# Layer 1 self-attention in a six-stage decoder kernel: probabilities left unnormalised, sums taken from a column of ones beside the values, division after the values' product

## What was changed

The exponentials are no longer summed, inverted or scaled: `sums`, the reciprocal per head and the 32 operations of GpSimd on the probabilities go, and the transposes wait for the exponentials themselves. The padding of the values is set to one in place of zero, so that row 8 of each head's 32 rows of the product is the sum of its exponentials. After each group of four heads the product (copied out as before) is transposed back to tokens by two transposes; VectorE inverts the sums and multiplies; at the end two transposes, a copy by ScalarE and two matmuls with the unspread output weights take the place of the eight matmuls. One of the two sets of query tiles is cleared ahead of the layer norm's power, the other set and the values' padding after the queries are picked. The keys of the first group are projected and prepared ahead of its queries. The number of filler matmuls (`keep_busy`) at one place is 2 in place of 3. The output weights are loaded with one transfer in place of four, and their clearing in stage 1 goes.

```diff
--- before.py
+++ after.py
@@ -83,7 +83,7 @@
         self.shared_down = sb(ctx, "f0_shared_down", [IN0, P])
 
         self.qkv1 = sb(ctx, "a1_wqkv", [P, 3 * P])
-        self.wo1 = sb(ctx, "a1_wo", [P, H1 // 4, P])
+        self.wo1 = sb(ctx, "a1_wo", [P, P])
         self.bo1 = sb(ctx, "a1_bo", [P, P])
         self.position = sb(ctx, "query_position", [P, NQ])
 
@@ -211,11 +211,6 @@
         self.vpad = sb("vpad", [KC, heads, 32])
         self.cmask = None if shared_by_heads else sb("cmask", [P, KC], BF16)
         self.mraw = sb("mraw", [P, NQ, KC], I32) if shared_by_heads else None
-
-
-def spread_heads(w, hd):
-
-    return w.rearrange("(g j e) n -> j e g n", j=4, e=hd)
 
 
 def preloads(k):
@@ -241,7 +236,7 @@
               (k.shared_gate[:], d["shared_gate_T"]), (k.shared_down[:], d["shared_down_T"]),
               (k.qkv1[:], d["L1_attn_w_qkv"]), (k.bo1[:], d["L1_attn_b_out"].partition_broadcast(P)),
               (k.position[:], d["query_position"])]
-    loads += [(k.wo1[32 * j:32 * j + HD1, :, :], spread_heads(d["L1_attn_w_out"], HD1)[j]) for j in range(4)]
+    loads += [(k.wo1[:], d["L1_attn_w_out"])]
     loads += [(k.gate1[:], d["L1_ffn_gate_w"]), (k.bias1[:], d["dense_1_b_T"]), (k.bias2[:], d["L1_ffn_dense_2_b"])]
     return loads
 
@@ -646,8 +641,7 @@
 
                 v.memset(k.cross[1].bcol[:], 0.0)
                 v.memset(k.cross[1].brow[:, 0, :], 0.0)
-                v.memset(k.nothing[:], 0.0)
-                v.memset(k.wo1[:], 0.0).then_inc(k.cleared, 1)
+                v.memset(k.nothing[:], 0.0).then_inc(k.cleared, 1)
                 v.wait_ge(s["x_in"], 16)
                 layernorm_vector(k, v, k.x, twice=True)
 
@@ -1700,19 +1694,24 @@
         ks = [sb(f"ks{r}", [P, S], F32R) for r in range(2)]
         sc = [sb(f"sc{r}", [P, S]) for r in range(4)]
         nmax = sb("nmax", [P, RPROB, NQ])
-        sums = sb("sums", [P, RPROB, NQ])
-        rsum = sb("rsum", [P, RPROB, NQ])
+        rsum = sb("rsum", [P, G, NQ, 4])
         prob = sb("prob", [P, RPROB, NQ, S])
         pt = [[sb(f"pt{r}{j}", [P, sum(EVAC)]) for j in range(4)] for r in range(2)]
         oT = sb("oT", [P, G, SQ])
+        osc = sb("osc", [P, NQ, H1, HD1])
+        oscT = sb("oscT", [P, SQ])
         early = sb("early", [P, 1])
-        names = ("vpad_zero q_zero picked zq_picked zTr zqTr zT_out zqT_out q_done k_done qhi_ready khi_ready qk_ready v_done "
-                 "v_out score tile_scored exp_done rs_ready prob_ready ptr pt_a pt_v pv o_out y_done")
+        names = ("vpad_set q_zero picked zq_picked zTr zqTr zT_out zqT_out q_done k_done qhi_ready khi_ready qk_ready v_done "
+                 "v_out score tile_scored exp_done ptr pt_a pt_v pv o_out turned o_scaled oscTr osc_out y_done")
         s = {n: k.sem("a1_" + n) for n in names.split()}
         ps = k.ps
 
         def key_bank(g):
             return TB if g else OB
+
+        def by_token():
+
+            return ps[:, TB, 0:SQ].rearrange("p (t j c) -> p t j c", t=NQ, c=32)
 
         def transposed_bank(h, n):
 
@@ -1735,24 +1734,22 @@
 
             @block.gpsimd
             def _(pool):
-                layernorm_pool(k, pool)
-                for r in range(2):
+                def clear_queries(r):
                     for j in range(4):
                         pool.memset(qz[r][j][:].bitcast(F32), 0.0).then_inc(s["q_zero"], 1)
-                pool.memset(vpad[:].rearrange("p t h e -> p (t h e)"), 0.0).then_inc(s["vpad_zero"], 1)
-                for h in range(H1):
-
-                    pool.wait_ge(s["rs_ready"], h + 1)
-                    for i in range(NQ):
-                        last = pool.tensor_scalar(prob[:, h % RPROB, i, 0:KEYS[i]], prob[:, h % RPROB, i, 0:KEYS[i]],
-                                                  rsum[:, h % RPROB, i:i + 1], 0.0, ALU.mult, ALU.add)
-                    last.then_inc(s["prob_ready"], 1)
+
+                clear_queries(0)
+                layernorm_pool(k, pool)
+
+                pool.wait_ge(s["zq_picked"], 2)
+                clear_queries(1)
+                pool.memset(vpad[:].rearrange("p t h e -> p (t h e)"), 1.0).then_inc(s["vpad_set"], 1)
 
             @block.vector
             def _(v):
                 layernorm_vector(k, v, k.x)
 
-                step = chain(v, s["picked"])
+                step = inverted = chain(v, s["picked"])
                 for src, dst in ((k.z, k.zq), (k.x, k.xq)):
                     for i, (even, odd) in enumerate((FIRST, SECOND)):
                         last = v.tensor_scalar(dst[:, i, :], src[:, even, :], pick[:, i, 0:1], None, ALU.mult)
@@ -1762,12 +1759,12 @@
                     if src is k.z:
                         last.then_inc(s["zq_picked"], 1)
                 step(last)
-                v.tensor_tensor(k.xq[:], k.xq[:], k.bo1[:].unsqueeze(1).to_broadcast([P, NQ, P]), ALU.add)
-                v.wait_ge(s["q_zero"], 8)
+                v.tensor_tensor(k.xq[:], k.xq[:], k.bo1[:].unsqueeze(1).to_broadcast([P, NQ, P]), ALU.add).then_inc(s["zq_picked"], 1)
 
                 def prepare_q(g, j):
                     r, rows = g % 2, slice(32 * j, 32 * j + 32)
                     if j == 0:
+                        v.wait_ge(s["q_zero"], 4 if g == 0 else 8)
                         v.wait_ge(s["qhi_ready"], g + 1)
                     last = v.scalar_tensor_tensor(qz[r][j][rows, :], qhi[rows, :].bitcast(F32), sel[0][rows, 0:1],
                                                   ps[rows, TB, 0:SQ], ALU.mult, ALU.add)
@@ -1789,9 +1786,11 @@
                                            mask[:, i, 0:KEYS[i]], -1.0, 3.0e38, ALU.add, ALU.min,
                                            nmax[:, h % RPROB, i:i + 1]).then_inc(s["tile_scored"], 1)
 
-                def invert(h):
-                    v.wait_ge(s["exp_done"], h * NQ + NQ)
-                    v.reciprocal(rsum[:, h % RPROB, :], sums[:, h % RPROB, :]).then_inc(s["rs_ready"], 1)
+                def scale_values(g):
+                    v.wait_ge(s["turned"], g + 1)
+                    inverted(v.reciprocal(rsum[:, g, :, :], by_token()[:, :, :, HD1]))
+                    v.tensor_tensor(osc[:, :, 4 * g:4 * g + 4, :], by_token()[:, :, :, 0:HD1],
+                                    rsum[:, g, :, :].unsqueeze(3).to_broadcast([P, NQ, 4, HD1]), ALU.mult).then_inc(s["o_scaled"], 1)
 
                 def evacuate(h):
                     v.wait_ge(s["ptr"], 2 * h + 2)
@@ -1799,21 +1798,18 @@
                         v.wait_ge(s["pv"], h // 4 - 1)
                     v.tensor_copy(pt[h // 4 % 2][h % 4][:, EVAC[0]:], transposed_bank(h, 1)).then_inc(s["pt_v"], 1)
 
+                prepare_k(0)
                 for j in range(4):
                     prepare_q(0, j)
-                prepare_k(0)
                 for h in range(AHEAD):
                     for i in range(NQ):
                         score(h, i)
-                invert(0)
                 for j in range(4):
                     prepare_q(1, j)
                 for h in range(H1):
                     for i in range(NQ):
                         if h + AHEAD < H1:
                             score(h + AHEAD, i)
-                        if i == 0 and h + 1 < H1:
-                            invert(h + 1)
                         if i == 0 and with_keys(h - 1):
                             prepare_k(with_keys(h - 1))
                     for j in range(4):
@@ -1821,8 +1817,11 @@
                             evacuate(h)
                         if with_queries(h):
                             prepare_q(with_queries(h), j)
+                    if h % 4 == 2 and h > 2:
+                        scale_values(h // 4 - 1)
+                scale_values(G - 1)
                 v.wait_ge(s["y_done"], 1)
-                v.tensor_tensor(k.xq[:], k.xq[:], ps[:, SB:SB + NQ, 0:P], ALU.add)
+                v.tensor_tensor(k.xq[:], k.xq[:], ps[:, SB + 1, 0:SQ].rearrange("p (t n) -> p t n", n=P), ALU.add)
 
             @block.scalar
             def _(act):
@@ -1841,7 +1840,7 @@
 
                         act.wait_ge(s["ptr"], 2 * (h - RPROB + 1))
                     act.activation(prob[:, h % RPROB, i, 0:KEYS[i]], sc[u % 4][:, 0:KEYS[i]], ACT.Exp, scale=-1.0,
-                                   bias=nmax[:, h % RPROB, i:i + 1], accum_out=sums[:, h % RPROB, i:i + 1]).then_inc(s["exp_done"], 1)
+                                   bias=nmax[:, h % RPROB, i:i + 1]).then_inc(s["exp_done"], 1)
 
                 def evacuate(h):
                     act.wait_ge(s["ptr"], 2 * h + 1)
@@ -1859,10 +1858,10 @@
                 act.activation(zT[:], k.bank(OB), ACT.Copy).then_inc(s["zT_out"], 1)
                 act.wait_ge(s["zqTr"], 1)
                 act.activation(zqT[:], ps[:, TB, 0:SQ], ACT.Copy).then_inc(s["zqT_out"], 1)
+                prepare_k(0)
                 prepare_q(0)
-                prepare_k(0)
                 act.wait_ge(s["v_done"], 1)
-                act.wait_ge(s["vpad_zero"], 1)
```

(34 more changed lines are left out.)

## What the kernel has to compute

```python
def _L1_attn_ref(x, w_qkv, w_out, b_out):        # x here is the normalised residual
    h, Hd = 16, 8
    qkv = jnp.einsum('btd,de->bte', x, w_qkv).reshape(B, T, 3, h, Hd)
    q, k, v = (jnp.transpose(qkv[:, :, n], (0, 2, 1, 3)) for n in range(3))
    logits = jnp.einsum('bhqd,bhkd->bhqk', q, k) * scale          # scale = 1/sqrt(8)
    logits = logits + (1.0 - mask)[None, None, :, :] * big_neg
    attn = jax.nn.softmax(logits, axis=-1)
    out = jnp.einsum('bhqk,bhkd->bhqd', attn, v)
    out = jnp.transpose(out, (0, 2, 1, 3)).reshape(B, T, D)
    return jnp.einsum('btd,de->bte', out, w_out) + b_out

x = x + _L1_attn_ref(_layernorm(x, axis=-1), L1_attn_w_qkv, L1_attn_w_out, L1_attn_b_out)
```

## Baseline

| | |
|---|---|
| time, median of 3 runs | 419.57 us (418.92 to 419.72) |
| profiled execution, its own time | 420.56 us |
| profiled execution, span of the slowest core (core 2) | 418.9 us (other cores 413.3 to 416.8) |
| mean granted TensorE clock of core 2 | 0.936 of full speed |
| busy in the span: PE / DVE / ACT / POOL | 369.5 / 276.0 / 268.4 / 238.9 us |
| this stage, window 310 to 350 us: PE / DVE / ACT / POOL busy | 30.35 / 30.13 / 31.21 / 18.09 us of 40 |

### Its profile

One profiled execution on the slowest core, in us unless ns is written; L12 is line 12 of the kernel. 1 busy time (PEld: TensorE's weight loads), 2 busy tenths in 40 slices (PEclk: granted clock), 3 DMA queues, 4 the chain that ended last, 5 costly groups with the idle time before them and its releaser, 6 DMA issues. The chain is left out here.

```text
span 418.9 us, 6828 instructions; the slowest of 8 cores (413.3 to 418.9 us)
## 1 busy us (share of the span) xinstructions
PE 369.5 (88%) x2149; PEld 250.1 (60%) x2149; DVE 276.0 (66%) x716; ACT 268.4 (64%) x599; POOL 238.9 (57%) x302
## 2 busy tenths in 40 slices
PE   8978799999889878999999999998767877787995
PEld 3756556565764636767777777754345555454695
DVE  4886777886326558599776666782777773644765
ACT  3896768876103727998888988761257874572552
POOL 4402988765108732589988888794413442781343
PEclk9996999999987969999999999999688899998599
DMA  7720000000000031522233221100710000000000
GB/s 156 144 52 2 1 2 2 1 2 0 2 0 2 2 96 52 155 77 75 77 100 103 66 86 52 50 27 0 226 75 1 3 0 2 2 2 0 1 2 13
DMA packets 28516, 17.87 MB, mean 43 GB/s; under 512 B 3576, under 2 KB 27584, under 8 KB 28480
## 3 DMA queue, kind: packets, MB, share of 16 engines
q1 hardware_dynamic: 28480, 17.44, 15.6%
HBM read 17.30 MB, written 0.13 MB: 42 GB/s over the span
## 5 line engine op out<-in xcount | busy, mean ns | idle before, releaser
L1595 ACT ACTIVATE f_act_h<-ps 128x512 f32<-128x512 f32 x80 | 47.1, 598 | 12.8 <-PE ps L254 11.7
L1611 DVE TENSOR_TENSOR f_hid<-f_act_h,ps 128x512 f32<-128x512 f32 x80 | 50.7, 677 | 4.0 <-PE ps L1490 4.0
L1458 POOL TENSOR_TENSOR f_hl<-f_hid,f_hh 128x512 fp32r<-128x512 f32 x39 | 50.8, 1307 | 2.6 <-ACT f_hh L1567 2.6
L1615 DVE TENSOR_TENSOR f_hl<-f_hid,f_hh 128x512 fp32r<-128x512 f32 x34 | 32.9, 968 | 26.7 <-ACT f_hh L1567 26.2
L1567 ACT ACTIVATE f_hh<-f_hid 128x512 fp32r<-128x512 f32 x73 | 45.8, 630 | 6.0 <-DVE f_hid L1611 6.0
L490 POOL TENSOR_SCALAR a_prob<-a_prob,a_rsum 128x130 f32<-128x130 f32 (+3 forms) x64 | 35.8, 576 | 19.5 <-DVE a_rsum L729 19.3
L604 ACT ACTIVATE a_prob<-a_sc,a_nmax 128x130 f32<-128x130 f32 (+3 forms) x64 | 35.4, 555 | 8.1 <-DVE a_nmax L722 7.6
L1450 POOL TENSOR_TENSOR f_gl<-f_raw_g,f_gh 128x512 fp32r<-128x512 f32 x20 | 30.1, 1503 | 17.3 <-ACT f_gh L1551 17.3
L260 PE MATMUL ps<-nothing 128*128 128x512 bf16 x95 | 33.2, 518 | 6.2 <-PEq L107 4.4
L1747 POOL TENSOR_SCALAR a_prob<-a_prob,a_rsum 128x256 f32<-128x256 f32 (+1 forms) x32 | 18.3, 586 | 32.0 <-DVE a_rsum L1794 32.0
L722 DVE CUSTOM_DVE_ANT_0 a_sc<-ps,a_bias 128x130 f32<-128x130 f32 (+3 forms) x64 | 28.3, 490 | 10.8 <-PE ps L845 7.1
(11 more groups left out here) (333 smaller groups left out, 910.1 us busy)
## 6 DMA issues: line engine op xcount, KB each, us to landing
f_raw_g<-in_expert_gates SPq DMA_DIRECT2D x20, 256.0 KB, 3.4
f_raw_d<-in_expert_downs SPq DMA_DIRECT2D x20, 256.0 KB, 3.0
f_dense<-in_dense_pairs SPq DMA_DIRECT2D x4, 768.0 KB, 9.7
a_qn<-in_L_attn_w_q SPq DMA_DIRECT2D x1, 512.0 KB, 6.0
a_kn<-in_L_attn_w_kv SPq DMA_DIRECT2D x1, 512.0 KB, 8.2
a_vv<-in_L_attn_w_kv SPq DMA_DIRECT2D x1, 512.0 KB, 9.2
a_wo<-in_L_attn_w_out SPq DMA_DIRECT2D x1, 512.0 KB, 6.2
x_resid<-in_x SPq DMA_DIRECT2D x1, 256.0 KB, 3.3
```

The source lines that it names most:

```text
L1458: pool.tensor_tensor(hl[w % R][:], hid[w % R][:], hh[w % R][:].bitcast(F32), ALU.subtract).then_inc(s["hl_odd"], 1)
L1595: act.activation(act_h[w % RA][:], k.bank(HB[w % len(HB)]), ACT.Silu).then_inc(s["act_done"], 1)
L1611: v.tensor_tensor(hid[w % R][:], act_h[w % RA][:], k.bank(CB[w % len(CB)]), ALU.mult).then_inc(s["hid_done"], 1)
L1615: v.tensor_tensor(hl[w % R][:], hid[w % R][:], hh[w % R][:].bitcast(F32), ALU.subtract).then_inc(s["hl_even"], 1)
```

## A guess before measuring

No engine was full; the head's chain through VectorE, ScalarE and GpSimd back to the transposes bound. Start 2.5 plus loop and drain 5.0 less tail 0.8 gave 6.7 us less: 419.6 to 412.9 us, range 409.0 to 416.5.

## On the chip

Change in run time: -0.65%.

The kernel after takes 417.99 us against 419.92 us for the kernel before, medians of 20 executions each, run side by side; the ratio is 0.9935 with a 95% interval of 0.9915 to 0.9956. That is 0.65% or 2.7 us less. The forecast was 6.7 us less, 412.9 us, with a range of 409.0 to 416.5 us. Comparisons leave out the executions in which the cores of a die ran over 1% longer at a lower clock, so a ratio can differ a little from that of two medians.

What follows compares the result with a forecast made beforehand.

Steps and rivals of the forecast that it cites:

- the stage's start: Changed stage before the head loop: clearing moved off ln_out, one filler fewer and keys first, minus 2.5 us.
- the head loop and its drain: Head loop minus 3.5 us from a shorter chain, drain minus 1.5 us as the last head skips GpSimd: minus 5.0 us.
- a longer tail: Stage's end: product turned, inverted, scaled, turned back and copied, about 2.9 us in place of 2.1: plus 0.8 us.
- The step that failed: Sum over the changed stage taken straight off the kernel's time: 6.7 us less, 419.6 becomes 412.9 us.
- The rival named: Changed stage: waits for o_scaled draw more low-clock stretches of PE, 8 us come back, 420.9 us; chance of slower 0.03.
- the quicker ln_out: Stage's start: four ln_out take about 1.2 us, not 4.39, then fillers ahead of the transposes bind: 2.2 us go.
- one filler fewer and the keys first: Stage's start: these two changes together give 0.3 us more.

## Afterwards

### Why the prediction failed: the stage's gain was right, its way to the end was not

The forecast was: 2.5 us from the stage's start, 5.0 from the head loop and its drain, 0.8 lost in a longer tail, 6.7 us in all, and all of it off the kernel's time. The stage gave 6.57 us (62.75 to 56.18, mean of the cores). The kernel gave 2.7 us (ratio 0.9935, 0.9915 to 0.9956) and took 418.0 us, above the forecast range of 409.0 to 416.5.

**The step that failed** is the one that carried the stage's gain unchanged to the kernel's end. The prediction counted the new tail's length and not what its gaps do to TensorE's clock, and it had no term for any other stage. Before, the tail's 16 output matmuls were 2.05 us of solid work; after, TensorE does 0.44, 0.44 and 0.71 us of work with 0.49, 0.56 and 0.47 us of idle time ahead of each, while VectorE and ScalarE work: on core 6 it was busy for 1.70 of the 4 us ahead of the next stage, against 3.14 before. Then the clock fell to 0.50 (1.2 GHz in place of 2.4) around the start of the next stage, on every core, and that stage's eight fillers (matmuls whose result nobody reads) took up to 3.62 us in place of 1.89, with the transposes of the layer norm waiting behind them. That stage went from 21.8 to 23.6 us.

**The main cause is shown by undoing it alone.** The bare gaps in the new tail brought the low clock on which the next stage lost 1.8 us. With two filler matmuls in each of the three gaps, and nothing else changed, no core met the low clock there, the next stage took 21.79 us again, the changed stage lost nothing, and the kernel took 413.7 us, ratio 0.9864 (0.9835 to 0.9893) in place of 0.9935. That is 5.7 us less than before (4.5 to 6.9), so with the gaps filled the stage's 6.6 us arrive within the interval. With the change's start alone, whose tail is the old one, the next stage also took 21.78 us. With half of the next stage's fillers and the bare tail the seven cores that met the low clock took 22.5 us, so about 1.1 of the 1.8 us went through fillers at half speed. Over eight profiles the count is the same: in the four kernels with the bare tail 30 of 32 cores met the next stage's fillers at the low clock, in the four with the old tail or a filled one none of 32, and the two cores that escaped took 21.75 and 21.76 us. So a thin tail does not bring it every time. A denser loop as the reason is ruled out: with a loop 2.4 us faster the loss was much the same (24.0 us), and with more work on TensorE it was gone. The Trainium skill says in "TensorE: Matmul & The Clock Gate", section "What's actually happening", that TensorE is throttled by default and that recent activity releases it; the trace of core 6 agrees, 0.50 behind the thin tail and 1.00 behind the filled one.

**The rival named was near but in the wrong place.** It said that the stage's own schedule might draw more spells of low clock (stretches at 0.60 to 0.72 of full speed on core 2; there were four between 300 and 330 us, not three) through its waits for o_scaled, the signal that a group's product is scaled, and give 8 us back. Spells did come, but what they cost for certain lay in the stage after it.

**The start was mis-sized**: forecast 2.5 us, measured 4.7 (alone on the kernel before: 4.72, from 62.75 to 58.03 us). The prediction took 2.2 us for the quicker ln_out, the layer norm's output, because it let the fillers ahead of the transposes bind by their 4.87 us on core 2, the core it had read. That is their time at half clock, which this core alone had there; on the seven others they took 3.18 us. After the change they took 3.18 us on five cores, where the transposes came 3.3 us earlier, and 4.6 to 4.9 us on three, where they did bind and the gain was 2.4 to 2.6 us. The other term was 0.3 us for one filler fewer and the keys first, but from the picking of the queries to the first scores it took 6.5 us in place of 8.0. Most of that looks like the clock: before, seven of eight cores had a clock of 0.50 in this stretch, and the eighth took 6.6 us. Reading all cores would have shown both. What was right is the mechanism: four ln_out operations took 4.39 us beside GpSimd's clearing and 1.11 us without it. The Trainium skill, "GPSIMD Engine Reference", section "Specifications", says that GpSimd shares its SBUF interfaces with VectorE, with contention for VectorE's two-port modes; this trace agrees for VectorE's tensor_scalar, the operation that writes ln_out.

**The loop was mis-sized the other way**: forecast 5.0 us with its drain, measured 2.45 (43.91 to 41.46 from the first score to the last copy of a product). Late heads went from 2.13 to 1.49 us, as the shorter chain should give. But the change added a wait that the prediction named only as a risk for the clock: the last group's queries are projected into the bank in which the first group's product is turned, and so wait until VectorE has scaled it, 1.37 us of idle TensorE, and the step from head 6 to 7 took 3.68 us. With the turning moved to heads 10 and 11 that step took 1.75 us and the loop 39.01 us, 4.9 less than before: so about half of the forecast 5.0 us was lost to this wait and to what the low clock did behind it (2.1 us between two cores with the low clock in the same place). That kernel still measured no more than 0.9906 (0.9865 to 0.9948), since the next stage took 24.0 us.

**The tail** was forecast at 0.8 us more and measured 0.57 (3.84 to 4.41 us from the last copy of a product to the next stage). That the stage's sum came out right was luck: start and loop missed by 2.2 and 2.6 us in opposite directions.

**What stays open.** The fillers in the tail brought 3.0 us by the two ratios (1.5 to 4.5), and the next stage explains 1.8. Where two kernels that differ by these fillers alone were measured beside the same executions of the kernel before (both with a clearing put back in stage 1), the ratios went from 0.9906 to 0.9868, 1.6 us, and the next stage explains all of it (23.43 to 21.79 us), so the excess may lie in the first measurement. One thing was particular to that kernel's profile: its stage 1 took 1.6 us more, with a granted clock of 0.81 to 0.83 from 25 to 30 us on all eight cores, where the seven other profiles show 1.00. It is not of the change's making, as three other kernels with the same stage 1 took 120.8 to 121.0 us against 121.2 before; how many of the timed executions had it is not known. The last stage took 38.5 to 38.6 us in three of the four kernels with the bare tail and 36.7 to 37.7 in the four without, but 37.1 in the fourth with it; it was not settled whether a spell moves later ones or this is scatter.

### What to carry to other kernels

When a change replaces a block of matmuls by a chain of small steps between engines, price the clock of what follows, not only the chain: look at the granted clock behind the place and at the fillers and matmuls there, and if TensorE goes thin, put a few fillers into the waits; here six of them cost nothing, and the kernel with them was 3.0 us faster (1.5 to 4.5), where the change alone had shown 2.7. Add up a gain by stage on all cores, since a stage can keep its promise while the one behind it gives the gain back. When a new use of a PSUM bank is put between two old ones, ask which engine now waits for it; moving it to where the bank is free was worth 2.4 us of the loop. When a trace is read for a price, read all cores: here the one that was read had its fillers at half clock, and seven had not.

### What the hardware showed that was not expected

- Short gaps were enough here: no single idle time of TensorE between the last values' product and the next stage's fillers is over 1.35 us in either kernel, and yet the clock halved behind the one (on all eight cores) and not behind the other. Fillers do not shield a stage when they themselves meet the low clock: eight take 3.62 us in place of 1.89 and hold up the work behind them.
- VectorE waited out the whole of GpSimd's clearing, nine memsets back to back from 296.11 to 299.93 us: a tensor_scalar of 128x128 with a median of 0.34 us, begun at 296.20, took 3.8 us, while the scalar_tensor_tensor operations of the queries took 1.95 us for four with a clearing beside them and without.
